# A decoder layer on one core: two of three norms scaled on ScalarE, one mostly on GpSimd, packed input, more PSUM banks for the first and last batches, k and v in one group, and a new order of the work

## What was changed

- For norms 2 and 3 VectorE computes only shift = -mean * rstd (128x2), and ScalarE does the scaling as rstd * x + shift. For norm 1 VectorE still scales batches 0 and 1, GpSimd the other six.
- All inputs lie in one packed array, loaded in eight pieces in the order of first use; the biases come already spread over the partitions.
- Self-attention of batches 1 and 2 uses pv_bank and ffn_bank. The feed-forward part of batch 6 uses self_bank and cross_bank, that of batch 7 ffn_bank and max_pair.
- k and v of a batch are computed as one step, into the two halves of cross_bank.
- The router's maxima are written with a stride of 7, so that the copy of the best two is not needed.
- The products nobody reads: none between the steps of batch 0, 18 instead of 11 ahead of the first.
- Every engine's list is new. The convolution stays on TensorE, in the last step of the feed-forward part.

The loads, the banks and the waits on them:

```diff
-WEIGHTS = [("qkv", 3 * C), ("proj", C), ("q", C), ("k", C), ("v", C), ("o", C), ("gate", EM * I),
-           ("up", EM * I), ("down", 2 * C), ("router", E), ("conv", KC)]
+FIELDS = [("x0", T * C), ("qkv", 3 * C),
+          ("k", C), ("v", C), ("ctx0", S),
+          ("proj", C), ("q", C), ("bproj", C),
+          ("x12", 2 * T * C), ("ctx1", S),
+          ("o", C), ("gate", EM * I), ("up", EM * I), ("down", 2 * C), ("router", E), ("conv", KC), ("conv_b", C), ("rbias", T * E),
+          ("ctx2", (B - 2) * S), ("x3", (B - 3) * T * C)]
+PIECES = [("x0", "qkv"), ("qkv", "k"), ("k", "proj"), ("proj", "x12"), ("x12", "o"), ("o", "ctx2"), ("ctx2", "x3"), ("x3", None)]
...
-        WARM_START, WARM_STEP = 11, 2
+        WARM_START, FIRST_NORMS = 18, 2
...
         def wait_x(engine, b):
-            engine.wait_ge(x_in[min(b.c, 2)], 16)
+            wait_for(engine, "x0" if b.c == 0 else "x12" if b.c < 3 else "x3")
...
+        def wait_norm1(engine, b):
+
+            if b.since(FIRST_NORMS):
+                engine.wait_ge(xn_done[1], b.count(2, 2 - 2 * FIRST_NORMS))
+            else:
+                engine.wait_ge(xn1_first, b.count(2, 2))
+
+        def bank_of_self(b):
+
+            return (self_bank, pv_bank, ffn_bank)[b.c] if b.c < 3 else self_bank
+
+        def bank_of_ffn(b, what):
+
+            x, router, gate0, gate1, hidden, down = {
+                B - 2: (self_bank, cross_bank, self_bank, cross_bank, self_bank, cross_bank),
+                B - 1: (ffn_bank, ffn_bank, max_pair[:, 0:512], max_pair[:, 512:1024], ffn_bank, max_pair[:, 0:512]),
+            }.get(b.c, (ffn_bank,) * 6)
+            return {"x": x, "router": router, "gate_up": (gate0, gate1), "hidden": hidden, "down": down}[what]
...
-            ctx_v = ctxT.rearrange("c (b s) -> c b s", s=S)
-
-            def load(_, what):
-                if what < 3:
-                    these = (slice(0, 1), slice(1, 2), slice(2, B))[what]
-                    sp.dma_start(xin[:, these, :, :], x_v[:, these]).then_inc(x_in[what], 16)
-                elif what < 5:
-                    these = (slice(0, 1), slice(1, B))[what - 3]
...
+            def load(_, i):
+                first, after = PIECES[i]
+                cols = slice(fields[first], fields[after] if after else None)
+                sp.dma_start(loaded[:, cols], packed[:, cols]).then_inc(piece_in[i], 16)
```

The norms and the router's maxima:

```diff
+            def normalise(b, _):
+
+                t = norm[1]
+                pool.wait_ge(rstd_done[1], b.count(1, 1))
+                wait_x(pool, b)
+                pool.wait_ge(pe_x_t, b.count(1, -1))
+                for i in range(T):
+                    nc.gpsimd.tensor_scalar(t["out"][b.par][:, i, :], x_of(b)[:, i, :], t["mv"][b.par][:, i, 0:1],
+                                            t["rstd"][b.par][:, i:i + 1], ALU.subtract, ALU.mult).then_inc(xn_done[1], 1)
...
+            def normalise(n):
+                t = norm[n]
+
+                def go(b, _):
+                    act.wait_ge(shift_done[n], b.count(1, 1))
+                    if b.since(2):
+                        act.wait_ge({2: pe_norm_t, 3: pe_ffn_x_t}[n], b.count(1, -1))
+                        if n == 3:
+                            act.wait_ge(skip_done, b.count(2, -2))
+                    source = {2: x1[b.c % 4], 3: x2[b.par]}[n]
+                    for i in range(T):
+                        nc.scalar.activation(t["out"][b.par][:, i, :], source[:, i, :], ACT.Identity, bias=t["shift"][b.par][:, i:i + 1],
+                                             scale=t["rstd"][b.par][:, i:i + 1]).then_inc(xn_done[n], 1)
+                return go
...
-            def normalise(n):
...
-                        dve.wait_ge({1: pe_x_t, 2: pe_norm_t, 3: pe_ffn_x_t}[n], b.count(1, -1))
...
-                    for i in range(T):
-                        nc.vector.tensor_scalar(t["out"][b.par][:, i, :], source(n, b)[:, i, :], t["mv"][b.par][:, i, 0:1],
-                                                t["rstd"][b.par][:, i:i + 1], ALU.subtract, ALU.mult).then_inc(xn_done[n], 1)
+                        dve.wait_ge(xn_done[n], b.count(2, -2))
+                    nc.vector.scalar_tensor_tensor(out=t["shift"][b.par][:, :], in0=t["mv"][b.par][:, :, 0], scalar=-1.0,
+                                                   in1=t["rstd"][b.par][:, :], op0=ALU.mult, op1=ALU.mult).then_inc(shift_done[n], 1)
                 return go
+
+            def first_norm1(b, _):
+
+                t = norm[1]
+                dve.wait_ge(rstd_done[1], b.count(1, 1))
+                for i in range(T):
+                    nc.vector.tensor_scalar(t["out"][b.par][:, i, :], x_of(b)[:, i, :], t["mv"][b.par][:, i, 0:1],
+                                            t["rstd"][b.par][:, i:i + 1], ALU.subtract, ALU.mult).then_inc(xn1_first, 1)
...
-                        nc.vector.max(best[:, t, :], biased[:, t, 0:E]).then_inc(route, 1)
+                        nc.vector.max(match[:, t, 0:50:7], biased[:, t, 0:E]).then_inc(route, 1)
                 elif i == 2:
-                    nc.vector.tensor_copy(match[:, :, 0:2], best[:, :, 0:2]).then_inc(route, 1)
+                    for t in range(T):
+                        nc.vector.match_replace(picked[:, t, :], match[:, t, 0:8], biased[:, t, :], PICKED).then_inc(route, 1)
                 elif i == 3:
-                    for t in range(T):
```

TensorE's steps:

```diff
-            def keep_warm(step):
-
-
-                def go(b, arg):
-                    step(b, arg)
-                    if b.c < 1:
-                        warm(WARM_STEP)
-                return go
...
             def self_x_t(b, _):
-                pe.wait_ge(xn_done[1], b.count(2, 2))
-                if b.since(1):
-                    pe.wait_ge(x1_done, b.count(1))
-                two_transposes(self_bank, norm[1]["out"][b.par]).then_inc(pe_x_t, 1)
+                wait_norm1(pe, b)
+                if b.since(3):
+                    pe.wait_ge(x1_done, 1 if b.c == 3 else b.count(1))
+                two_transposes(bank_of_self(b), norm[1]["out"][b.par]).then_inc(pe_x_t, 1)
...
-            def cross_k(b, _):
+            def cross_k_v(b, _):
                 wait_ctx(pe, b)
-                pe.wait_ge(weights_in, 16)
+                wait_for(pe, "k")
                 if b.since(1):
                     pe.wait_ge(rest_done["q"], b.count(1))
-                mm(cross_bank[:, 0:S], w["k"], ctxin[:, b.c, :]).then_inc(pe_k, 1)
-
-            def cross_v(b, _):
-                pe.wait_ge(rest_done["k"], b.count(1, 1))
+                mm(cross_bank[:, 0:S], w["k"], ctx_of(b))
                 for i in range(T):
-                    ins = mm(cross_bank[:, i * C:(i + 1) * C], ctxin[:, b.c, i * P:(i + 1) * P], w["v"])
-                ins.then_inc(pe_v, 1)
+                    ins = mm(cross_bank[:, S + i * C:S + (i + 1) * C], ctx_of(b)[:, i * P:(i + 1) * P], w["v"])
+                ins.then_inc(pe_k_v, 1)
...
             def ffn_x_t(b, _):
                 pe.wait_ge(xn_done[3], b.count(2, 2))
-                if b.since(1):
-                    pe.wait_ge(result_done, b.count(1))
-                two_transposes(ffn_bank, norm[3]["out"][b.par]).then_inc(pe_ffn_x_t, 1)
+                if b.c == 0:
+                    pe.wait_ge(x1_done, 3)
+                elif b.c == B - 2:
+                    pe.wait_ge(x1_done, B)
+                else:
+                    pe.wait_ge(result_done, min(b.c, B - 2))
+                two_transposes(bank_of_ffn(b, "x"), norm[3]["out"][b.par]).then_inc(pe_ffn_x_t, 1)
 
             def ffn_router(b, _):
                 pe.wait_ge(x3T_done, b.count(1, 1))
+                wait_for(pe, "router")
+                if b.c == B - 2:
+                    pe.wait_ge(rest_done["q"], B)
...
             def ffn_gate_up(b, t):
-                if t == 0:
+                if b.c == B - 1:
+                    pe.wait_ge(x3T_done, B)
+                    pe.wait_ge(max_read, PER_BATCH * B)
+                elif b.c == B - 2 and t == 0:
+                    pe.wait_ge(x3T_done, B - 1)
+                elif b.c == B - 2 or t == 0:
                     pe.wait_ge(tanr_done, b.count(1, 1))
                 else:
                     pe.wait_ge(hid0_done, b.count(2, 1))
-                mm(ffn_bank[:, :], x3T[b.par][:, KC - 1 + t * P:KC - 1 + (t + 1) * P], w_gate_up).then_inc(pe_gate_up, 1)
+                mm(bank_of_ffn(b, "gate_up")[t][:, :], x3T[b.par][:, KC - 1 + t * P:KC - 1 + (t + 1) * P], w_gate_up).then_inc(pe_gate_up, 1)
...
             pe.wait_ge(consts, 3)
             warm(WARM_START)
```

The start and the end of TensorE's list:

```diff
-        self_x_t.0.0 self_q1.0.0 self_kv.0.0 self_sum.0.0 self_out.0.0 self_o_t.0.0 self_proj.0.0 self_x_t.1.0
...
-        o2_t.6.0 ffn_down.5.0 o_proj.6.0 soft.7.3 pv.7.0 soft.7.4 ffn_x_t.6.0 soft.7.5 ffn_router.6.0 ffn_gate_up.6.0
-        pv.7.1 ffn_gate_up.6.1 out_t.7.0 o2_t.7.0 ffn_hid_t.6.0 o_proj.7.0 ffn_down.6.0 ffn_x_t.7.0 ffn_router.7.0
-        ffn_gate_up.7.0 ffn_gate_up.7.1 ffn_hid_t.7.0 ffn_down.7.0
```

(46 more changed lines are left out.)

365 lines of the change are left out of this document (170 added, 195 removed).

## The program it belongs to

```python
def reference(x, ctx, ...):                  # B=8 batches, S=256 rows, C=128 columns, 16 heads of 8
    # 1: linear self-attention, phi(z) = elu(z) + 1
    q, k, v = split(layernorm(x) @ Wqkv.T);  q, k = phi(q), phi(k)
    kv = einsum('bnhd,bnhm->bhdm', k, v);    k_sum = k.sum(axis=1)
    o = einsum('bnhd,bhdm->bnhm', q, kv) / (einsum('bnhd,bhd->bnh', q, k_sum) + 1e-6)
    x = x + o @ Wproj.T + bproj
    # 2: causal cross-attention to the context, 256 x 256 scores of each head
    q, k, v = layernorm(x) @ Wq.T, ctx @ Wk.T, ctx @ Wv.T
    x = x + softmax(where(causal, q @ k.T / sqrt(8), -inf)) @ v @ Wo.T
    # 3: 8 experts, 2 picked of each row: four MLPs with I=64, three plain ones, plus a convolution
    y = layernorm(x)
    s = sigmoid(y @ Wr);  idx = top_k(s + router_bias, 2);  cw = scatter(s[idx] / (sum(s[idx]) + 1e-9))
    mlp = (silu(y @ Wg[e]) * (y @ Wu[e])) @ Wd[e]                      # e = 0..3
    routed = sum_e cw[e] * mlp[e] + (cw[4] + cw[6]) * y + cw[7] * relu(y)
    return x + routed + causal_depthwise_conv(y, conv_w, taps=4) + conv_b
```

## Baseline

| | |
|---|---|
| time, median of 3 runs | 224.11 us (223.13 to 224.75) |
| span of the profiled execution | 222.3 us |
| PE busy | 191.4 us (86%) |
| DVE busy | 171.7 us (77%) |
| ACT busy | 111.1 us (50%) |
| POOL busy | 108.1 us (49%) |
| 0 to 40 us: PE, DVE busy | 30.6 us, 29.8 us |
| 40 to 180 us: PE, DVE busy | 130.5 us, 125.6 us |
| 180 to 222 us: PE, DVE busy | 30.4 us, 16.3 us |
| ACT, relu of 128x128 with a scale per row | 396 ns each |

### Its profile

The page is one execution under the profiler, slowest core; times in us unless marked ns, Lnnn a source line. Parts: engine busy times, 40 slices in busy tenths (PEclk is TensorE's granted clock), DMA queues, the critical chain, the costliest instruction groups (busy, mean ns, idle before and its releaser), DMA issues.

```text
span 222.3 us, 5680 instructions
## 1 busy us (share of the span) xinstructions
PE 191.4 (86%) x1922; PEld 130.1 (59%) x1922; DVE 171.7 (77%) x474; ACT 111.1 (50%) x241; POOL 108.1 (49%) x200
## 2 busy tenths in 40 slices
PE   7877597989999899999989998998989797877665
PEld 7764364556566568646854685666557366446054
DVE  5847979987998999998889997997898973544320
ACT  2215243576876475678525963583672683331120
POOL 7644524664839435727355356456344646323130
PEclk9999969999999999999999999999999999799557
DMA  4861310311112112011003001210120001000000
GB/s 110 268 191 47 89 47 24 85 51 52 52 38 65 52 36 72 16 54 52 23 16 87 18 25 50 74 52 13 43 59 3 25 3 50 3 1 24 0 0 24
DMA packets 19892, 11.07 MB, mean 50 GB/s; under 512 B 2692, under 2 KB 19588, under 8 KB 19864
## 3 DMA queue, kind: packets, MB, share of 16 engines
q1 hardware_dynamic: 19864, 10.72, 17.2%
HBM read 3.16 MB, written 1.05 MB: 19 GB/s over the span
## 4 chain that ended last, share of the span: by engine, by line
PE 33%; issue 27%; DVE 22%; POOL 12%; ACT 4%; DVEq 0%; POOLq 0%; ACTq 0%
PE ffn_bank L896 7%; PE self_bank L896 7%; DVE xn L696 5%; PE pv_bank L896 4%; DVE negmax L768 4%; PE max_pair L896 4%; POOL probs L477 3%; PE soft_pair L896 3%; POOL rstd L451 3%; PE cross_bank L896 3%; POOL base L509 2%; DVE stats L671 2%; ACT probs L587 1%; PE self_bank L900 1%; POOL vareps L446 1%
## 5 line engine op out<-in xcount | busy, mean ns | idle before, releaser
L768 DVE TENSOR_REDUCE negmax<-max_pair 128x4 f32<-128x1024 f32 (+1 forms) x48 | 58.1, 1211 | 2.9 <-PE max_pair L896 2.8
L587 ACT ACTIVATE probs<-soft_pair 128x1024 f32<-128x1024 f32 x48 | 49.2, 1025 | 8.4 <-PE soft_pair L896 7.9
L477 POOL TENSOR_SCALAR_AFFINE_SELECT probs<-probs 128x512 f32<-128x512 f32 (+1 forms) x48 | 38.0, 795 | 29.3 <-ACT probs L587 29.2
L896 PE MATMUL ffn_bank<-W,x3T 128*128 128x8 f32 (+1 forms) x64 | 24.5, 480 | 2.9 <-DVE hraw L852 1.4
L896 PE MATMUL pv_bank<-probs,vs 128*32 128x128 f32 (+1 forms) x512 | 25.3, 340 | 0.3 <-DVE x L799 0.3
L494 POOL TENSOR_TENSOR hid<-hraw,cw 128x256 f32<-128x256 f32 x16 | 10.0, 623 | 27.3 <-DVE hraw L852 13.2
L896 PEld LDWEIGHTS pv_bank<-probs,vs 128*32 128x32 f32 x512 | 14.9, 113 | 11.6 <-issue 3.4
L696 DVE TENSOR_SCALAR xn<-x,mv,rstd 128x128 f32<-128x128 f32 x32 | 15.3, 524 | 5.9 <-POOL rstd L451 5.9
L896 PE MATMUL soft_pair<-qs,ks 64*128 64x256 bf16 (+1 forms) x256 | 18.8, 246 | 0.1
L896 PE MATMUL max_pair<-ks,qs 64*128 64x128 bf16 (+1 forms) x256 | 18.7, 245 | 0.0
L896 PE MATMUL ffn_bank<-taps,x3T 128*128 128x128 f32 x128 | 18.2, 289 | 0.0
(11 more groups left out here) (120 smaller groups left out, 390.3 us busy)
## 6 DMA issues: line engine op xcount, KB each, us to landing
ks<-kparts SPq DMA_DIRECT2D x48, 64.0 KB, 2.0
qs<-qparts SPq DMA_DIRECT2D x48, 64.0 KB, 2.0
out_dram<-result SPq DMA_DIRECT2D x8, 128.0 KB, 1.8
ctxin<-ctxT_dram SPq DMA_DIRECT2D x1, 896.0 KB, 8.8
xin<-x_dram SPq DMA_DIRECT2D x1, 768.0 KB, 10.8
W<-weights_dram SPq DMA_DIRECT2D x1, 710.0 KB, 6.2
qs<-maxparts SPq DMA_DIRECT2D x32, 4.0 KB
xin<-x_dram SPq DMA_DIRECT2D x2, 128.0 KB, 3.6
```

Source lines behind the costliest of these rows:

```text
L477: nc.gpsimd.affine_select(out=v, in_=v, compare_op=ALU.is_ge, fill=0.0, base=0, pattern=[[0, n], [1, P]], channel_multiplier=-1).then_inc( ...
L587: nc.scalar.activation(probs[b.par][g][:, k, :], soft_pair[:, :], ACT.Exp).then_inc(exp_done, 1)
L768: nc.vector.tensor_reduce(maxima, max_pair[:, :].rearrange("p (u h k) -> p u h k", u=2, h=n), AX.X, ALU.max, negate=True).then_inc(max_rea ...
L896: return nc.tensor.matmul(out, lhsT, rhs, start=start, stop=stop, skip_group_check=True)
```

## A guess before measuring

VectorE and TensorE were taken to fill 40 to 180 us, and each batch's chain through one PSUM bank to pace the rest. 224 - 7 (full stretch) - 5 (head) - 6 (tail) = 206 us, 198 to 217 in 8 cases of 10.

## Timing with the edit

The edit saved 7.5% of the run time.

The changed kernel takes 206.69 us (median of 4 runs, 205.51 to 207.46), the kernel before 223.62 us in the same runs (221.66 to 224.75). The ratio is 0.9254 with a 95% interval of 0.9189 to 0.9318: 17 us or 7.5% faster. The prediction of 206 us, 198 to 217, held.

What follows compares the result with a forecast made beforehand.

Steps and rivals of the forecast that it cites:

- VectorE's relief in the full stretch: From 40 to 180 us: taking net 19 us off VectorE, some 14 of them there, was to gain 7 us.
- the start: Before 40 us: three banks let batches 0, 1 and 2 overlap in self-attention and filler goes; 5 us gained.
- the end: After 180 us: own banks for batches 6 and 7 let their two feed-forwards run together; 6 us gained.
- the clock of 0.62: In the tail, after 180 us: TensorE's granted clock was noted as falling to 0.62.
- longer start: Before 40 us: a loss already set off within the 5 us head gain, with no size of its own.
- The account of its load: VectorE, whole kernel: 23 us of work leaves, sixteen shifts bring about 4 us, net 19 us less.
- The rival: Late ScalarE norms make TensorE wait 1 us for 16, head and tail give nothing: about 230 us; slower by over 1%: 0.05.

## Looking back

### Why the prediction was right

The time came out at 206.69 us where 206 us had been forecast. The prediction took 7 us off for VectorE's relief in the full stretch, 5 us for the start and 6 us for the end. The end's size was near. The start and the full stretch were not: the start grew longer, and the stretch between shrank by more than forecast and mostly for another reason. That the sum agrees to 1 us is luck.

**The main cause is that the first and above all the last batches no longer share one PSUM bank.** With every feed-forward part in one bank again and the order of the steps chosen anew for it, but all the rest of the change kept, the kernel took 221.8 us, 15 us more than the change and within 1% of the kernel before (ratio 0.9927); with the order of the change kept as far as it could be, 228.4 us. So the other parts together show almost no gain as long as the end runs through one bank. With self-attention in one bank the kernel took 217.8 us, 11 us more (order chosen anew too). With all three norms scaled on VectorE it took 209.4 us, 3 us more. In the kernel before, moving the scaling of norms 2 and 3 alone gave 221.7 us (ratio 1.0022, 0.9884 to 1.0160), and a new order alone 224.7 us: neither is a gain that can be told from none. These prices add up to more than 17 us, since each part taken out leaves the others worse placed; they are not shares. The banks were only taken away, never given to the kernel before alone, and so what they would bring there without the rest is not shown.

**The end, forecast at 6 us because batches 6 and 7 would run side by side: right, and the mechanism too.** From the last reduction over the scores to the end it is 33.9 us instead of 41.0, 7.1 us less, while TensorE has 250 instructions to do there instead of 205. Batch 7's feed-forward part took 16.2 us in one bank and takes 10.1 us in its own. Part of it is clock: with nothing but products that nobody reads added behind the steps of the last batch, the kernel before took 220.3 us, about 3 us less. The prediction named the clock of 0.62 but gave it no term of its own. What it did not see is that the end also serves the middle: the end holds 45 of TensorE's instructions more than before. With one bank and much the same work there (241 and 250 instructions), it took 50.8 us in one kernel and 54.0 us in the other. So the further banks are what makes it pay to leave that work to the end.

**The start, forecast at 5 us because three banks let batches 0 to 2 overlap: right that they overlap, wrong about where it shows and how much.** The first scores start no earlier (33.0 us against 31.3). What is gained is work done by then: batches 2 and 3 have their key-value sums, where before batch 2 had only its projections. So the gain shows between the first and the last reduction. Taking the banks away cost 11 us, but that is no measure of what they gave: the kernel before has one bank too and reaches the scores at 31.3 us, the changed kernel with one bank at 41.5 us, at a clock of 0.56 from 18 to 41 us. With the products that nobody reads put back between the steps of batch 0 it still took 37.9 us, and 8 to 12 us over the changed kernel with as few products at the start. On the other side the "longer start" that was set off against the 5 us without a number was a real loss: the first rows are ready at 6.5 us and TensorE is still in products that nobody reads until 8.8 us. With 11 of them instead of 18 the kernel took 202.6 us and with 8 of them 201.5 us.

**VectorE, forecast at 7 us of the full stretch: too large.** The account of its load was nearly right (22.3 us less measured, 19 counted; 44 of the 48 scaling instructions left it, not 40 as the prediction wrote, whose sum had them all). But a busy share of 90% was taken for a bound. Putting the scaling of norms 2 and 3 back cost 1.0 us, putting all of it back 2.7 us; the stretch from the first to the last reduction grew by 2.5 and 3.9 us. Against the kernel before that stretch is 13.1 us shorter, so the relief of VectorE is the smaller part of it. The larger part is that work was moved out to both ends: 67 of TensorE's instructions fewer, and 15.0 us less of its busy time, while its idle time there did not fall (11.5 us before, 13.4 after). In the kernel before, moving two norms alone shortened that stretch by 6.7 us in the profiled execution, of which 2.3 us were lost again in a longer start and end; over its runs no gain can be told from none.

**The rival, 230 us by late norms on ScalarE, did not come about.** TensorE's products waited 2.7 us and its weight loads 1.7 us in all for rows scaled on ScalarE, where the rival had 16 us, and the chain that ended last has 4% on ScalarE. The 32 scalings take 487 ns each, and not the 396 ns of the relu by which they were priced, and the 12 on GpSimd 840 ns: 14.0 and 10.0 us that both engines had to spare (60% and 58% busy).

Not tried alone: the packed input, k and v in one step, and the copy that the stride saves. The first bn_stats starts at 4.04 us before and 4.05 us after, so the packing brought nothing to the first norm.

### What to carry to other kernels

At the start and at the end of a pipelined kernel, look for PSUM banks whose owner has not begun or is done: giving them to the batches that would otherwise queue in one bank was worth more here than relieving the engine with the second highest load: 11 and 15 us were lost when they were taken away, 3 us when the load was put back. A price found by taking a part away holds for the kernel with all the rest in place, and need not be what that part gave. Cut the trace at the first and last instruction of the costliest repeated step and count what lies in each part, since an engine that is 90% full there may be no bound: here, the stretch grew by 3.9 us when 14.6 us of work, over the whole kernel, were put back on it. Price filler products at both ends: where TensorE is idle anyway and its clock falls they are a gain (about 3 us), where they outlast the wait they fill they are a loss (with 18 of them 5.2 us against 8).

### What the runs showed of the hardware

- The scaling of 128x128 by two values of each row took 371 ns on VectorE in the four that the change left at the start, 501 and 400 ns on average in the kernel with all norms on VectorE, 524 and 514 ns in the kernel before; the same instruction took 840 ns on GpSimd, and rstd * x + shift took 487 ns on ScalarE. The Trainium skill, in Trainium Architecture — The Big Picture, "The five engines, in one table", puts GpSimd at half of VectorE's speed for such work; here it is 2.3 times slower than VectorE's 371 ns and 1.6 times slower than its 524 ns. Why VectorE's own time varies by that much was not tried.
- The time of one and the same kernel followed the granted clock: the kernel before took 219.12 us at 0.991 and 224.54 us at 0.954. More products in its end took it to 220.30 us at 0.975 to 0.992.
- TensorE's clock falls where it waits and rises with filler: the last 12 us of the kernel before ran 29 instructions at a mean clock of 0.62, and with two products behind each step the last 13 us ran 49 at 0.98. A feed-forward product on 512 columns, two instructions, took 1.96 and 2.08 us in that end, and 1.02 and 1.13 us with filler.
